# Down layer of seven experts: weights stationary, activations moving, results turned back in 32 by 32 blocks

## What was changed

For experts 0 to 6 `down` holds blocks of the down weights stationary and moves all 320 slots, into four PSUM banks (4 to 7), one for each 128 output channels: 12 matmuls of 320 columns a step, where there were 8 of 512. The result lies channels by slots, and VectorE turns it back with four transposes in 32 by 32 blocks for each expert; the host permutes the down weights' columns for this. The copies of the 64-row tail on ScalarE and the addition on VectorE go. The low part of the hidden activations is one subtraction of 320 columns, not two of 64 and 256. The store of an expert's results is four DMAs of 512-byte pieces, not two of 2 KB rows. Expert 7 keeps the old form (`last_down`), with its first transposes of picks behind its first down step, since bank 7 is in use until then.

```diff
-        ye = [at(j * NS * D, NS, D) for j in range(2)]
+        ye = [at(j * NS * D, DC * SLOTS) for j in range(2)]
...
-            def down(n, f, first=False, final=False):
-
-                pe.wait_ge(hid_low, n["n"] * (2 * FC) + (2 * f + 2))
+            def down(n, f, first=False):
+
+                pe.wait_ge(hid_low, n["n"] * FC + (f + 1))
+                h = [hsplit[f % 2][:, part * SLOTS:(part + 1) * SLOTS] for part in range(2)]
+                for c in range(DC):
+                    if f == 0 and not first:
+                        pe.wait_ge(y_evac, n["n"] * DC + (c - DC + 1))
+                    o = 2 * DC * P + c * P
+                    mm = three_terms(ps[:, 4 + c, 0:SLOTS], [part[:, o:o + P] for part in wsplit[f % RING]], h,
+                                     f == 0, f == FC - 1)
+                mm.then_inc(down_done, 1)
+
+            def last_down(f, final):
+
+                pe.wait_ge(hid_low, (NE - 1) * FC + 2 * f + 2)
...
             def transpose_picks(i):
 
                 pe.wait_ge(picked, 3 + NT // 2)
-                if i:
+                if i == 0:
+                    pe.wait_ge(y_evac, (NE - 1) * DC)
+                else:
                     pe.wait_ge(pick_out, i)
...
-                    if last:
+                    if not last:
+                        down(n, f, first)
+                        continue
+                    if f:
                         transpose_picks(f)
-                    down(n, f, first, last and f == FC - 1)
+                    last_down(f, f == FC - 1)
+                    if f == 0:
+                        transpose_picks(f)
...
-            def tail_out(n, first=False):
-
-                act.wait_ge(down_done, n * FC + FC)
-                if not first:
-                    act.wait_ge(y_evac, n * NS)
-                nc.scalar.copy(ytail[0:LAST, :], ps[LAST:P, 4 + NS - 1, :]).then_inc(tail_high, 1)
...
             def results_out(n, j, half):
                 dve.wait_ge(down_done, n * FC + FC)
                 if half is not None:
-                    dve.wait_ge(y_out[j], half * 32)
-                for s in range(NS - 1):
-                    V.tensor_copy(ye[j][:, s, :], ps[:, 4 + s, :]).then_inc(y_evac, 1)
-                dve.wait_ge(tail_high, n + 1)
-                V.tensor_tensor(ye[j][0:LAST, NS - 1, :], ps[0:LAST, 4 + NS - 1, :], ytail[0:LAST, :],
-                                ALU.add).then_inc(y_evac, 1)
+                    dve.wait_ge(y_out[j], half * 64)
+                rows = ye[j].rearrange("p (s c r) -> p c s r", c=DC, r=Q)
+                for c in range(DC):
+                    V.transpose(rows[:, c, :, :], ps[:, 4 + c, 0:SLOTS].rearrange("p (s r) -> p s r", r=Q)).then_inc(y_evac, 1)
...
-                    for lo, hi, to in ((SLOTS - LAST, SLOTS, SLOTS), (0, SLOTS - LAST, SLOTS + LAST)):
+                    for lo, hi, to in ((SLOTS - LAST, SLOTS, SLOTS), (0, SLOTS - LAST, SLOTS + LAST)) if last else ((0, SLOTS, SLOTS),):
...
             def store(n, j):
-                pool.wait_ge(y_evac, n * NS + NS)
+                pool.wait_ge(y_evac, n * DC + DC)
                 rows = ys[bass.ds(n * SLOTS, SLOTS), :]
-                pool.dma_start(rows[0:(NS - 1) * P, :].rearrange("(s p) d -> p s d", p=P),
-                               ye[j][:, 0:NS - 1, :]).then_inc(y_out[j], 16)
-                pool.dma_start(rows[(NS - 1) * P:SLOTS, :], ye[j][0:LAST, NS - 1, :]).then_inc(y_out[j], 16)
+                for q in range(P // Q):
+                    pool.dma_start(rows[:, q * P:(q + 1) * P].rearrange("(s r) w -> r s w", r=Q),
+                                   ye[j][q * Q:(q + 1) * Q, :].rearrange("p (s w) -> p s w", w=P)).then_inc(y_out[j], 16)
```

More of the change, by code:

```diff
@@ L267, in perceiver_program @@
         yg = [at(33920 + j * 2 * D, TOPK, D) for j in range(4)]
-        ytail = at(3072, D)
         pick_last = lnw[:, 0:6, :].rearrange("p r d -> p (r d)").rearrange("p (i s) -> p i s", s=NS * P)
@@ L316, in perceiver_program @@
         w_high, w_low, xt_done, xt_high, xt_low = map(sem, ("w_high", "w_low", "xt_done", "xt_high", "xt_low"))
-        gu_done, silu_done, hid_done, hid_high, hid_low, down_done, tail_high, y_evac = map(
-            sem, ("gu_done", "silu_done", "hid_done", "hid_high", "hid_low", "down_done", "tail_high", "y_evac"))
+        gu_done, silu_done, hid_done, hid_high, hid_low, down_done, y_evac = map(
+            sem, ("gu_done", "silu_done", "hid_done", "hid_high", "hid_low", "down_done", "y_evac"))
         y_out = [sem(f"y_out{j}") for j in range(2)]
@@ L895, in gate_up @@
                     mm.then_inc(gu_done, 1)
-            def down(n, f, first=False, final=False):
-                pe.wait_ge(hid_low, n["n"] * (2 * FC) + (2 * f + 2))
+            def down(n, f, first=False):
[10 more added lines that the diff above has]
+                pe.wait_ge(hid_low, (NE - 1) * FC + 2 * f + 2)
                 h, wh, wl = hsplit[f % 2], wsplit[f % RING][0][:, 2 * DC * P:UW], wsplit[f % RING][1][:, 2 * DC * P:UW]
                 for s in range(NS):
-                    if f == 0 and not first:
-                        pe.wait_ge(y_evac, n["n"] * NS + (s - NS + 1))
+                    if f == 0:
+                        pe.wait_ge(y_evac, (NE - 2) * DC + s + 1)
                     hi = h[:, s * P:(s + 1) * P]
@@ L1221, in picks_out, with expert @@
                                ps[:, 7, 0:NS * P].rearrange("p (s t) -> p s t", t=P)).then_inc(pick_out, 1)
-            def expert(n, j, first=False, last=False, second=False):
+            def expert(n, j, first=False, last=False):
                 for f in range(FC):
@@ L1234, in expert @@
                         picks_out(f - 1)
-                    if f == 0 and not first:
-                        tail_out(n - 1, second)
                     if not (last and f + AHEAD >= FC):
@@ L1257, in _ @@
             expert(0, 0, first=True)
-            expert(1, 1, second=True)
+            expert(1, 1)
             expert(2, 0)
@@ L1264, in _ @@
             picks_out(NT - 1)
-            act.wait_ge(y_out[1], 32 * (NE // 2 - 1))
+            act.wait_ge(y_out[1], 64 * (NE // 2 - 1))
             for s in range(NS):
@@ L1832, in expert @@
                     if not (first and f < 2):
-                        dve.wait_ge(hid_low, n * (2 * FC) + (2 * f - 2))
+                        dve.wait_ge(hid_low, n * FC + (2 * f - 2 if last and f else f - 1))
                     V.tensor_tensor(hid[f % 2], sg[f % 2], ps[:, 2 + f % 2, 0:SLOTS], ALU.mult).then_inc(hid_done, 1)
@@ L2011, in _ @@
             store(NE - 2, 0)
-            pool.wait_ge(y_out[0], 32 * (NE // 2))
-            pool.wait_ge(y_out[1], 32 * (NE // 2 - 1))
+            pool.wait_ge(y_out[0], 64 * (NE // 2))
+            pool.wait_ge(y_out[1], 64 * (NE // 2 - 1))
             pool.wait_ge(idx_done, 3)
@@ L2075 @@
              for w in (v["L0_ffn_gate_proj_w"], v["L0_ffn_up_proj_w"])]
-            + [v["L0_ffn_down_proj_w"].transpose(0, 2, 1).reshape(NE * FC, P, D)], axis=2),
+            + [np.concatenate([w[:NE - 1].reshape((NE - 1) * FC, P, P // Q, DC, Q).transpose(0, 1, 3, 2, 4).reshape(-1, P, D),
+                               w[NE - 1:].reshape(FC, P, D)])
+               for w in (v["L0_ffn_down_proj_w"].transpose(0, 2, 1),)], axis=2),
         "ident": np.eye(P, dtype=f), "own": same.astype(f),
```

## The program it belongs to

```python
logits = xf @ gate_w.T
probs = jax.nn.softmax(logits, axis=-1)
top_p, top_i = jax.lax.top_k(probs, K)          # K = 2
w = top_p / (jnp.sum(top_p, axis=-1, keepdims=True) + 1e-09)
capacity = int(CAPACITY_FACTOR * T / E)          # 1.25 * 1024 / 8 = 160
...
for e in range(E):                               # E = 8
    g = jax.nn.silu(xf @ gate_proj_w[e].T)       # 512 -> 1024
    u = xf @ up_proj_w[e].T                      # 512 -> 1024
    y = g * u @ down_proj_w[e].T                 # 1024 -> 512
    out = out + comb[:, e:e + 1] * y
```

## The kernel as it stood

| what | value |
|---|---|
| median of 3 runs | 1015.85 us (1015.83 to 1023.59) |
| span of the profiled execution | 1015.2 us |
| TensorE matmul busy | 996.6 us, 98% |
| VectorE busy | 618.2 us, 61% |
| ScalarE busy | 397.7 us, 39% |
| GpSimd busy | 210.7 us, 21% |
| share of TensorE in the chain that ended last | 87% |
| `down` (L908) in that chain | 10% |
| gate and up (L892) in that chain | 20% |

### Profiler output for the unedited kernel

How to read it: one execution, slowest core, us unless ns; L and a number is a source line. 1 busy time by engine, 2 the same in 40 slices (tenths; PEclk the granted TensorE clock), 3 DMA queues, 4 the chain that set the end, 5 groups by cost and what they waited for, 6 DMA issues and landing times.

```text
span 1015.2 us, 14027 instructions
## 1 busy us (share of the span) xinstructions
PE 996.6 (98%) x5188; PEld 761.7 (75%) x5188; DVE 618.2 (61%) x1191; ACT 397.7 (39%) x638; POOL 210.7 (21%) x188
## 2 busy tenths in 40 slices
PE   7999999999999999999999999999999999999998
PEld 4886444444454558878888888898999999999997
DVE  6268443445656565896466766677666666656666
ACT  2332211213111143355667542534544544445441
POOL 2053400002000036454422124720000000000051
PEclk9999999999999999999999998999999999999999
DMA  9809589999999922023311100885664656645443
GB/s 290 316 1 389 242 341 422 406 410 396 411 390 408 375 81 82 1 86 112 109 46 34 32 2 6 303 264 174 183 196 139 204 168 184 186 154 181 153 143 135
DMA packets 45511, 206.91 MB, mean 204 GB/s; under 512 B 5536, under 2 KB 16032, under 8 KB 41232
## 3 DMA queue, kind: packets, MB, share of 16 engines
q1 hardware_dynamic: 40256, 187.95, 51.4%
q0 software_dynamic: 5200, 18.22, 5.1%
HBM read 190.04 MB, written 16.12 MB: 203 GB/s over the span
## 4 chain that ended last, share of the span: by engine, by line
PE 87%; DVE 8%; issue 1%; ACT 1%; DMA 1%; SPq 0%; POOL 0%; ACTq 0%; DVEq 0%
PE ps L476 28%; PE ps L892 20%; PE ps L908 10%; PE ps L640 9%; PE ps L611 8%; PE ps L470 1%; PE ps L588 1%; PE ps L621 1%; DVE stats L1278 1%; PE ps L644 1%; PE ps L933 1%; ACT w L1203 1%; PE ps L802 1%; DMA xr<-in_x 1%; PE ps L522 1%
## 5 line engine op out<-in xcount | busy, mean ns | idle before, releaser
L892 PE MATMUL ps<-x,w 128*128 128x320 f32 x1536 | 235.3, 309 | 2.2 <-DVE x L1861 1.1
L892 PEld LDWEIGHTS ps<-x,w 128*128 128x128 f32 x1536 | 230.0, 188 | 7.6 <-DVE w L1802 1.4
L1802 DVE TENSOR_TENSOR w<-big,w 128x1536 fp32r<-128x1536 f32 x64 | 112.4, 1758 | 80.7 <-ACT w L1203 80.1
L908 PE MATMUL ps<-w,hsplit 128*128 128x512 f32 x512 | 128.8, 393 | 0.0
L1203 ACT CAST w<-big 128x1536 fp32r<-128x1536 f32 x64 | 94.4, 1479 | 29.5 <-PE ps L908 29.5
L908 PEld LDWEIGHTS ps<-w,hsplit 128*128 128x128 f32 x512 | 93.3, 188 | 16.5
L611 PE MATMUL ps<-big 128*64 128x512 f32 (+2 forms) x512 | 98.2, 499 | 0.6 <-DVE s_stat L1458 0.6
L476 PE MATMUL ps<-xcT,u 128*128 128x512 f32 x432 | 98.2, 389 | 0.0
L476 PEld LDWEIGHTS ps<-xcT,u 128*128 128x128 f32 x432 | 81.0, 188 | 17.1 <-DVE xcT L1590 0.2
L640 PE MATMUL ps<-big 128*64 128x512 f32 x384 | 89.5, 599 | 2.1 <-DVE big L1437 0.5
L1232 ACT CAST hsplit<-big 128x320 fp32r<-128x320 f32 x64 | 29.4, 460 | 136.1 <-DVE big L1834 134.3
(11 more groups left out here) (337 smaller groups left out, 1528.6 us busy)
## 6 DMA issues: line engine op xcount, KB each, us to landing
big<-in_ctxT SPq DMA_DIRECT2D x16, 3202.0 KB, 16.6
big<-in_ctx SPq DMA_DIRECT2D x16, 3072.0 KB
big<-in_w_units SPq DMA_DIRECT2D x64, 768.0 KB, 4.3
big<-in_dense_units SPq DMA_DIRECT2D x41, 256.0 KB, 2.7
xs<-big POOLq DMA_DIRECT2D x1, 5120.0 KB, 17.4
big<-in_gate_units SPq DMA_DIRECT2D x12, 384.0 KB, 2.9
hr<-xs SPq DMA_DIRECT2D x28, 160.0 KB, 5.5
ys<-big POOLq DMA_DIRECT2D x7, 512.0 KB, 3.3
```

Source lines behind the costliest of these rows:

```text
L892: mm = nc.tensor.matmul(ps[:, 2 * part + f % 2, 0:SLOTS], wsplit[f % RING][w][:, c:c + P], xsplit[j][x][:, d, :], start=(d == 0 and w + x ...
L908: mm = nc.tensor.matmul(ps[:, 4 + s, :], x, w, start=(f == 0 and k == 0), stop=(f == FC - 1 and k == len(terms) - 1))
L1802: V.tensor_tensor(wsplit[f % RING][1][:], wraw[f % RING], wsplit[f % RING][0][:].bitcast(F32), ALU.subtract).then_inc(w_low, 1)
```

## Timing with the edit

Run time stayed within half a per cent, down by 0.31%.

The kernel became faster by 0.3%: 1013.5 us in the median of 20 runs, against 1016.79 us of 20 runs of the kernel before, and the ratio is 0.9969 with a 95% interval of 0.9954 to 0.9983. That is 3.2 us of 1016.79 us (1.7 to 4.7 us). The forecast said 1011.4 us, which is 4.4 us less than the 1015.85 us known then, the median of 3 runs.

The account below looks back on a forecast made before the run. TensorE was taken to bound the kernel, its matmul pace setting the gain: 0.08 us a step over 56 steps, about 4.4 us, so 1015.85 - 4.4 = 1011.4 us, with a range of 1009.0 to 1014.2 us.

Parts of the forecast that it names:

- the pace of 230 ns for 512 columns and 146 ns for 320 carries over to the new down product: Down product of experts 0 to 6: 12 matmuls of 320 columns, 1.76 us, replace 8 of 512, 1.84 us.
- The formula that the forecast drew from these prices: TensorE's matmul groups in a step: each matmul costs its columns and some 13 to 17 ns more.
- 56 steps gain 0.08 us each, 4.4 us in all: Down steps of seven experts: each step 0.08 us shorter, over 56 steps about 4.4 us.
- the step that said that from the first down product to the end of expert 6 matmuls follow one another without a gap: TensorE over experts 0 to 6: no gap between matmuls, so the difference in matmul pace is the change's worth.
- four transposes of about 0.50 us end 1 us before they are needed: VectorE's results out: four transposes take 2.0 us, ending near 789.2 us, before the next down product at 790.40 us.
- The feared way to end slower: Transposes at three times the price, 6 us an expert; TensorE waits some 3 us in each of seven experts, about 1032 us.
- a finer store costs nothing, except perhaps for expert 6: Store of results: smaller pieces have nearly two experts' time to land; expert 6's rows, gathered soon after, may cost a little.
- the relief of VectorE and ScalarE is worth nothing: VectorE's single subtraction and ScalarE's missing tail copy free engines that don't bound, so no gain from them.

## Looking back

### Why the prediction was nearly right, and which term was too large

The main cause of the 3.2 us is that the down product of a step needs fewer moving columns: 12 matmuls of 320 columns, 3840 in all, in the place of 8 of 512, 4096 in all. In price that is 12 x 147 ns against 8 x 230 ns. The tail tile of 64 slots had cost two whole matmuls of 512 columns. TensorE was busy without a gap in nearly all of these steps, so a step fell from 5.35 to 5.28 us and 3.5 us were won in 48 of the 56 steps. Two runs part this from everything else in the change. With the old 8 matmuls of 512 columns put into the changed kernel, and its transposes, single subtraction and four-piece store left in, the kernel took 0.9996 of the time before. With the new 12 matmuls of 320 columns put into the old kernel, and its copies, tail and store left in, it took 0.9956. And with 8 matmuls of 512 columns that hold the weights, as the changed kernel does, it took 1.0001 with a step of 5.35 us. Spans of runs with the same mean granted clock say it more sharply. At a clock of 0.998 their medians are 1013.3 us for the kernel before and 1009.55 us for the changed one, 1013.5 us with the old matmuls put back, 1009.8 us (2 runs) with only the new matmuls, and 1013.5 us with 512 columns moving against held weights. At the seven levels from 0.988 to 0.998 the changed kernel is ahead by 3.3 to 3.9 us. So "weights stationary" is not what gains; it is the form that lets 320 columns move and leaves no ragged tile.

The forecast of 1011.4 us lies 2.1 us under the measured 1013.5 us. Of that, 0.9 us is its starting point: the three runs known then had a median of 1015.85 us, the twenty runs one of 1016.79 us. The rest is the gain, 4.4 us forecast and 3.2 us measured.

Point by point:

- That the pace of 230 ns for 512 columns and 146 ns for 320 carries over to the new down product: it did. The new down group took 1.76 us, as forecast to the hundredth. The price was taken from matmuls of the same width beside it in the same loop. The formula that the forecast drew from these prices, the columns and some 13 to 17 ns more, does not hold at every width: with each matmul cut into two of 160 columns, one took 110 ns and not 80 ns. The Trainium skill, page "TensorE: Matmul & The Clock Gate", section "Back-to-back issue gap", gives for single matmuls at the upper clock a gap of the columns over 2.4 and 2.5 ns more, by which an estimate is 136 and 216 ns; the traces show 147 and 230 ns, 11 to 14 ns more. The same section's sustained 131 ns for 512 columns is not what this kernel shows with its 230 ns, and the measurement decides.
- That 56 steps gain 0.08 us each, 4.4 us in all: this term was too large, for two reasons. First, 0.08 us is the small difference of two readings, each good to about 0.01 us (and 56 times 0.08 is 4.5, not 4.4). By 48 steps the gain is 3.52 / 48 = 0.073 us each, so 56 steps come to 4.1 us. Second, the step that said that from the first down product to the end of expert 6 matmuls follow one another without a gap failed in expert 0. TensorE waits there for the low part of expert 1's last slots, which VectorE makes behind a weight split and a comparison. That wait already stood in the trace before (1.04 us idle), and it ended when VectorE was ready, so what TensorE won in expert 0's first seven steps it gave back: the idle time grew to 1.47 us, and 0.09 us was left of 0.51. With VectorE's order changed so that this low part comes first, the idle time went, the kernel took 0.9952 of the time before, and its median span at a clock of 0.998 was 1008.3 us, 1.25 us under that of the changed kernel. What is left of the forecast gain, 3.7 us by the traces, agrees with the 3.3 to 3.9 us at equal clock, and with the 3.2 us (1.7 to 4.7) of all runs.
- That four transposes of about 0.50 us end 1 us before they are needed: right, with room. Four took 1.71 us and ended 1.5 us before the next down product. The feared way to end slower, transposes at three times the price, was not there: one took 485 ns in the mean.
- That a finer store costs nothing, except perhaps for expert 6: right. GpSimd waited 5.7 us for the last pieces to land ahead of its gathers, where it had waited 3.9 us, and the stretch from expert 7's first gate and up group behind the hand-over to the end of the span took 57.06 us after and 57.01 us before. Whether the finer store costs something where it is waited for was not tried by itself.
- That the relief of VectorE and ScalarE is worth nothing: right. With the old matmuls put back and that relief kept, the kernel took 0.9996 of the time before, and its step was again 5.35 us.

### What to carry to other kernels

On a path where TensorE never stands still, count the matmuls of each width and price each width from a neighbour of the same width in the trace; ask which operand order leaves no ragged tile, and expect the microseconds that the difference says, not a relief from the engines around it. Multiply a gain for each step only by the steps that TensorE itself ends: look for the single idle times between them, since one wait for another engine gives back all that was won ahead of it. Narrow matmuls are not cheap in proportion, so a saving in columns that is bought with many short ones has to be measured.

### What the runs showed of the hardware that was not expected

A matmul of 160 columns with its own weight load of 128 columns comes every 110 ns, one of 320 every 147 ns, one of 512 every 230 ns, all at a granted clock of 1.00, the 2.4 GHz level. From 320 to 512 columns 83 ns are added for 192 columns, but from 160 to 320 only 37 ns for 160, so below some width something other than the columns sets the pace. Other products in the changed kernel's trace show the same floor. In its routing stage, at a granted clock of 1.00, 16 matmuls of 8 columns (of unrounded numbers, `logits` in the kernel), each with a load of 128 columns, take 634.73 - 632.98 = 1.75 us, 109 ns each:

```profile
632.98 1.90 PE L801 MATMUL ps<-gwT,big 128*128 128x8 f32 x16
634.73 1.08 PE L829 MATMUL ps<-oh_rk,ones 128*128 128x64 f32 x8
```

Twenty times as many columns, 160 in the place of 8, cost 1 ns more. The Trainium skill, page "TensorE: Matmul & The Clock Gate", section "LDWEIGHTS (loading the stationary operand)", gives a load's time as its columns over 1.2, an estimate of 107 ns for the 128 columns here; the measured 109 and 110 ns agree with a floor set by the load (the profile's 188 ns for one load is a duration in which loads overlap). That the load is this floor was not tried by itself: no run changed the load's width.

The profile's name for a wait can be wrong when several conditions stand ahead of one instruction: the 1.47 us ahead of expert 1 were marked "issue", and for the weight loads VectorE's weight split was named, but they vanished when VectorE's `x` came earlier.

The spread of one and the same kernel is larger than this change, and it goes with the clock. In the 20 runs of the changed kernel, spans of 1008.9 to 1010.2 us have a mean granted clock of 0.998, and spans of 1016.8 to 1018.7 us one of 0.988 to 0.990. In the traces the lower level falls into the short stage ahead of the experts, where the tokens are routed. In these windows of 620 to 660 us (engines' busy time, then clock, DMA share and GB/s) the changed kernel is first, and then the kernel with the old matmuls in it, whose profiled span was 1022.4 us:

```profile
620.00:660.00 40.00, 38.58 (x228) 36.44 (x228) 23.39 (x70) 15.92 (x23) 25.89 (x23) 0.87 0.58 225
```

```profile
620.00:660.00 40.00, 39.28 (x192) 36.48 (x191) 19.88 (x65) 12.62 (x19) 23.33 (x22) 0.70 0.46 171
```

A mean of 0.87 is a mixture of the two levels, 2.4 and 1.2 GHz: in the changed kernel's timeline, the same kind of matmul, 320 columns wide, comes every 0.27 us at 640.21 us and every 0.15 us at 647.28 us.

```profile
640.21 0.47 PE L841 MATMUL ps<-pick,row0low 128*128 128x320 f32 x1
640.48 0.47 PE L841 MATMUL ps<-pick,row1high 128*128 128x320 f32 x1
...
647.28 0.31 PE L841 MATMUL ps<-pick,row4high 128*128 128x320 f32 x1
647.43 0.31 PE L841 MATMUL ps<-pick,row4low 128*128 128x320 f32 x1
```

From 630.27 to 636.02 us, just before, TensorE had done only transposes of 128 columns and matmuls of 8 and 64 columns, after matmuls of 512; it was back at the upper level in the midst of these wide ones. The granted clock was 1.00 up to 636 us, 0.50 from 638 to 646 us and 1.00 from 647 us on. For a gain of 0.3% that means: compare the steps in the traces, or the spans of runs with the same mean granted clock, and take the medians of all runs only as a bound.
